# Gates ring widened and reordered, attention's first batch united ahead, scatter batches united with the next head tile

## The chip, the cores and the metric

One Trainium2 chip, one core. The metric is the device time in microseconds of one execution of the whole program, the median over several executions. The program is one fused kernel of nine stages; the change touches the last three of them: the gated node stage ("Gates", function `gated_nodes`), and the two halves of attention (function `attend`): a loop that gathers rows and computes logits ("the gathering loop"), and a loop that adds weighted rows into the output ("the scatter loop").

## The reference, cut to what matters

`x` has 50000 rows of 128, and there are 25000 edges `src`, `dst`. The last two layers are:

```python
# L2, its node part, on every node
z = sigmoid([h, agg] @ W_z + b_z)
r = sigmoid([h, agg] @ W_r + b_r)
h_tilde = tanh([r * h, agg] @ W_h + b_h)
new = (1 - z) * h + z * h_tilde            # then a residual, norm and score of each row
# L3, on every edge
h = x @ W
e = h[src] @ a[:128] + h[dst] @ a[128:]
att = softmax(e, axis=0)                    # over all 25000 edges
out = segment_sum(att[:, None] * h[dst], src, 50000)   # added onto the table
```

The scatter is a sum over equal `src`, so two edges with one `src` must not be added to the same row of the table by two writes in flight at once: a read-modify-write of one row that overlaps another loses an addition.

## The kernel before, in words

Every loop is written with `over_groups`: each engine has a list of parts with a delay, and in its round i it does, in the order of the list, each part for group i minus its delay. An engine runs its instructions strictly in order; between engines, semaphores count groups. So the order of the parts in a list, and their delays, are the schedule.

**Gates** (`gated_nodes`, lines 1985 to 2230) has 98 groups of 512 nodes. Per group: POOL cuts the edge sums out of a wide tile (L1136), PE turns them (L1147), ACT copies them (L1156), PE places them by node with a 0/1 matrix (L2157) that DVE makes (`mark`, L2073), ACT copies the result to `aT` (L2195, a ring of 2). PE multiplies for r (L2165, L2166), for z (L2169) and, still in the part `gates`, the first half of the candidate (L2172); the part `candidate` adds the second half (L2176). ACT takes the sigmoids (L2201, L2205) and the tanh (`bend`, L2211). DVE forms r*h (`reset_h`, L2078) and z (`add_z`, L2067). POOL mixes in three passes over a 128x512 tile (L2137, L2139, L2141). PE turns the result back (L2183), DVE adds the residual (`add`, L2086), takes statistics (`count` L2093, `measure` L2103), negates the mean (`centre`, L2110, L2111), ACT subtracts it (`above_mean`, L2219), and DVE weighs and sums (`weigh` L2118, `dot` L2122). SP issues all loads and the store of `above_rows` (L2047): before each round's store it issues the z load (L2038), which waits for `add_z` of the round before. `measure` may overwrite the ring of 3 `above` tiles only when that store, three groups back, has landed. The lists are:

```
DVE : add 6, weigh 8, count 6, mark 0, dot 8, measure 6, reset_h 2, add_z 2, centre 7
POOL: cut_out 0, mix 4
PE  : turn 1, gates 2, candidate 3, place_sums 1, turn_back 5
ACT : squash_z 3, bend 4, store 6, keep_rows 1, squash_r 2, sums_out 1, above_mean 7
```

**The gathering loop** (`attend`, first block) has 49 groups of 512 edges. POOL gathers four tiles of rows a group by indirect DMA (L2284). A `Lookup` finds a score per edge: DVE marks a lane matrix (L303), PE turns it (`turn_marks`, L327), ACT copies it to `markT` (`turned_marks`, L344), PE multiplies it with the score table (`look`, L335), DVE picks the column (L312). Beside it PE turns the gathered rows (`turn`, L2321), ACT copies them (`transposed`, L2342), PE multiplies by W (`multiply`, L2330), ACT keeps logits (L2346) and values (`keep_values`, L2348). PE's list: look -1, multiply 2, turn_marks -2, turn 1; ACT's: keep_values 3, turned_marks -2, transposed 1.

**The scatter loop** (`attend`, second block) has NB = 28 batches of TB = 7 tiles of 128 edges. Ahead of it stand the softmax's maximum and sum (a POOL all-reduce each, L2452 and L2454, and the exponential on ACT, L2438). Per batch DVE **unites** equal keys (`unite`): keys to float (L233), 7 comparisons of a key column with the batch's key row, 128 to 896 wide (L236), spare rows (L238), 7 products with a 0/1 mask that count earlier equal keys (L241), and the redirect (L244): a row that has an earlier twin goes to a spare row behind the table. Then DVE scales the messages (L2418), PE adds equal rows with 28 block products (L253, each is two instructions, so x56), ACT copies 896 columns (L2445), and POOL issues 7 indirect DMAs that add into `out` (L2463). POOL waits for all 7 of a batch to have landed before it issues the first of the next, since neighbouring batches may hold the same row.

Of the kernel before, what the change touches and what calls it, by code (L numbers as in the profile page):

```python
# [30 lines left out]
P = 128  # L31
# [103 lines left out]
class Shared:  # L135


    def __init__(self, nc, ctx):
# [3 lines left out]
        self.spare = self.keep("spare", [P, TB])  # L142
# [76 lines left out]
UNITE_STEPS = 5  # L219


def block_at(j, n):


    return j * (n + 1) // 2 * P


def unite(nc, sh, chain, eq, row, key, keyf, count, way, junk):

    chain.done(nc.vector.tensor_copy(keyf, key))  # L233
    for j in range(TB):
        at = block_at(j, j)
        last = nc.vector.tensor_scalar(eq[:, at:at + (j + 1) * P], row[:, 0:(j + 1) * P], keyf[:, j:j + 1], None, ALU.is_equal)  # L236
    chain.done(last)
    chain.done(nc.vector.tensor_tensor(way, sh.spare[:, :], keyf, ALU.subtract))  # L238
# [4 lines left out]
    chain.done(last)  # L243
    chain.done(nc.vector.scalar_tensor_tensor(way, count[:, :], 0.0, way, ALU.is_gt, ALU.mult))  # L244


def batch_sums(pe, out, eq, msg):


    for a in range(TB):  # L250
        for b in range(a, TB):
            at = block_at(b, b) + a * P
            last = pe.matmul(out(a), eq[:, at:at + P], msg[:, b, :], start=(b == a), stop=(b == TB - 1))  # L253
    return last
# [1726 lines left out]
def gated_nodes(nc, sh, so, tag, table, rows_turned, gate_part, wz, wr, wh, bz, br, bh, out, above_rows, wT, a_source):  # L1981
# [4 lines left out]
    with ExitStack() as ctx:  # L1986
# [4 lines left out]
        hT, z, z_part = ph.sb("hT", [P, R, GW]), ph.sb("z", [P, H, GW]), ph.sb("z_part", [P, H, GW])  # L1991
        aT, r, t = (ph.sb(n, [P, 2, GW]) for n in ("aT", "r", "t"))
# [19 lines left out]
        reset, gated, cand, cand_ready = (ph.sem(n) for n in ("reset", "gated", "candidate", "candidate_ready"))  # L2012
# [8 lines left out]
        def _(sp):  # L2021
# [5 lines left out]
            for first in range(NG * GW, PAD_ROW + 1, P):  # L2027
                rows = min(P, PAD_ROW + 1 - first)
                sp.dma_start(out[first:first + rows, :], sh.zeros[0:rows, 0:D]).then_inc(spare_cleared, 16)
# [21 lines left out]
            sp.wait_ge(spare_cleared, 16 * -(-(PAD_ROW + 1 - NG * GW) // P))  # L2051

        @block.vector
        def _(dve):
# [65 lines left out]
            def dot(g, s, k, back):  # L2120
# [3 lines left out]
                        (centre, 7), ring=R)  # L2124
# [20 lines left out]
        def _(pe):  # L2145
# [14 lines left out]
            def gates(g, s, k, back):  # L2160
# [5 lines left out]
                pe.matmul(psR[:, :], W["r"][:, 1, :], aT[:, s % 2, :], start=False, stop=True).then_inc(r_in, 1)  # L2166
                if back:
                    pe.wait_ge(z_summed, g)
                pe.matmul(psZ[:, :], W["z"][:, 1, :], aT[:, s % 2, :], start=True, stop=True).then_inc(z_in, 1)  # L2169
                if back >= 2:  # L2170
                    pe.wait_ge(cand_ready, g - 1)
                pe.matmul(psC[:, s % 2, :], W["h"][:, 1, :], aT[:, s % 2, :], start=True, stop=False).then_inc(gated, 1)  # L2172

            def candidate(g, s, k, back):
# [10 lines left out]
            over_groups(pe, NG, (spread.turn(pe), 1), (gates, 2), (candidate, 3), (place_sums, 1), (turn_back, 5), ring=R)  # L2185

        @block.scalar
        def _(act):
            act.wait_ge(weights_in, 128)

            def sums_out(g, s, k, back):
                act.wait_ge(spread.spread, g + 1)
                if back >= 2:
                    act.wait_ge(gated, g - 1)
                nc.scalar.activation(aT[:, s % 2, :], psA[:, :], ACT.Copy).then_inc(aT_ready, 1)  # L2195
# [37 lines left out]
def attend(nc, sh, tag, table, above_rows, w, wT, a_dst, sources, ends, src_rows, outside):  # L2233


    with ExitStack() as ctx:
# [3 lines left out]
        weight, spread = keep.sb("weight", [P, EG * T]), keep.sb("spread", [P, EG * T])  # L2240


        with ExitStack() as inner:
# [17 lines left out]
            def _(sp):  # L2261
# [3 lines left out]
                find.load(sp)  # L2265

# [21 lines left out]
            def _(dve):  # L2288
# [10 lines left out]
                over_groups(dve, EG, mark, choose, note, (note_spread, 1))  # L2299
                dve.wait_ge(rooted, 1)  # L2300
# [262 lines left out]
```

## Time and profile before

| what | value |
|---|---|
| median of 3 runs | 4420.47 us (4417.97 to 4423.18) |
| the profiled execution, its own time | 4419.1 us |
| its span in the trace | 4416.9 us |
| granted TensorE clock, mean | 0.921 |
| Gates, first to last `reset_h` (L2078) | 2880.6 to 3629.7 us |
| 3420 to 3600 us (Gates), busy in 180 us | PE 147.4, DVE 148.2, ACT 94.5, POOL 120.9 |
| 3680 to 3907 us (gathering), busy in 227 us | PE 209.8, DVE 157.0, ACT 73.4, POOL 171.2 |
| 4250 to 4350 us (scatter), busy in 100 us | PE 51.4, DVE 57.0, ACT 5.5, POOL 71.6 |

How to read it: the times of the trace are from the span's start; the whole execution is some 2 us longer than the span. Busy time of an engine counts its instructions alone, not waits. An fp32 matmul or transpose shows as two instructions (x8 is four of them). In a timeline row, the first number is the start, the second the duration, and the brackets hold the idle time before it and what ended it; "issue" is idle time that nothing recorded explains. Instructions of one engine overlap a little, so the spacing of starts is some 0.1 us less than the duration.

### The profile page before, as it was taken

The numbers are of one execution on the slowest core, as the hardware profiler recorded it, in microseconds if no ns is written. First come the engines' busy times: TensorE is split into PE (matmuls) and PEld (weight loads), VectorE is DVE, ScalarE is ACT, GpSimd is POOL, SyncE is SP. The second block draws the span as 40 slices with busy tenths as digits, with TensorE's granted clock in tenths as the row PEclk, the third lists the DMA queues.
The fourth block names the chain that finished last, engine by engine and source line by source line (L and its number), as shares of the span: only waits on it lengthen the run. The fifth ranks groups of instructions, "written<-read, shape, count | busy, mean of one in ns | idle before, by whom it ended". The sixth has DMA issues, their size and how long they took to land. (4 is left out here: it accounts for less than half of the span.)

```text
span 4416.9 us, 85622 instructions
## 1 busy us (share of the span) xinstructions
PE 3447.0 (78%) x18076; PEld 2395.4 (54%) x18076; DVE 3110.5 (70%) x11417; ACT 2028.6 (46%) x4453; POOL 2648.3 (60%) x3536
## 2 busy tenths in 40 slices
PE   4666476999899899777896999888888877965552
PEld 2332233888677799633684555554444445655542
DVE  8776676888554577667676888668888886676552
ACT  5776233888544333233334888755555552320000
POOL 0565575222376466677456777566666666747766
PEclk9898798999999999899997999999999998987776
DMA  0342112455599799611695666455555552224433
GB/s 16 98 89 63 46 51 65 156 162 164 183 327 323 258 316 317 226 51 51 234 336 171 207 212 211 172 179 183 184 183 183 183 179 56 53 65 59 55 51 28
DMA packets 453631, 679.02 MB, mean 154 GB/s; under 512 B 117182, under 2 KB 198376, under 8 KB 453430
## 3 DMA queue, kind: packets, MB, share of 16 engines
q1 hardware_dynamic: 324952, 484.08, 34.1%
q0 software_dynamic: 72128, 91.02, 9.9%
q10 hardware_dynamic: 56448, 102.79, 6.3%
q8 instruction: 36, 0.59, 0.1%
q14 instruction: 67, 0.55, 0.0%
HBM read 430.98 MB, written 246.63 MB: 153 GB/s over the span
## 5 line engine op out<-in xcount | busy, mean ns | idle before, releaser
L1136 POOL COPY nodes_cut<-sums_by_node 128x128 f32 x1568 | 478.0, 347 | 498.8 <-PE nodes_psK L1147 397.4
L1040 PE MATMUL edges_psS<-edges_own,edges_x 128*128 128x512 f32 (+3 forms) x1176 | 389.4, 480 | 199.5 <-issue 126.4
L1040 PEld LDWEIGHTS edges_psS<-edges_own,edges_x 128*128 128x128 f32 x1176 | 231.9, 207 | 415.4 <-issue 351.2
L1846 POOL DMA_INDIRECT edges_x<-x,edges_ends x392 | 375.1, 957 | 135.0 <-issue 111.3
L2463 POOL DMA_INDIRECT out<-attend_sum_sums,attend_sum_to x196 | 329.3, 1680 | 146.8 <-DMA out<-attend_sum_sums,attend_sum_to 68.7
L253 PE MATMUL attend_sum_psS<-attend_sum_msg,attend_sum_eq 128*128 128x128 f32 x1568 | 233.7, 323 | 206.5 <-DVE attend_sum_msg L2418 206.5
L253 PEld LDWEIGHTS attend_sum_psS<-attend_sum_msg,attend_sum_eq 128*128 128x128 f32 x1568 | 228.4, 237 | 211.8 <-DVE attend_sum_msg L2418 165.4
L707 POOL DMA_INDIRECT sorted_records<-spread_records,spread_to x196 | 192.4, 982 | 240.6 <-DVE spread_to L640 183.9
L1161 PE MATMUL nodes_psP<-nodes_sum_rows,nodes_place 128*128 128x128 f32 x2352 | 332.1, 284 | 0.0
L1156 ACT ACTIVATE nodes_sum_rows<-nodes_psK 128x512 f32<-128x512 f32 x392 | 232.9, 594 | 188.0 <-PE nodes_psK L1147 178.9
L1161 PEld LDWEIGHTS nodes_psP<-nodes_sum_rows,nodes_place 128*128 128x128 f32 x2352 | 286.6, 192 | 31.1 <-issue 21.1
L1147 PE MATMUL nodes_psK<-ident,nodes_cut 128*128 128x128 f32 x1568 | 241.8, 278 | 30.3 <-POOL nodes_cut L1136 21.4
L2137 POOL TENSOR_TENSOR nodes_t<-nodes_t,nodes_hT 128x512 f32<-128x512 f32 x98 | 124.4, 1269 | 231.3 <-ACT nodes_t L2211 231.3
L958 POOL DMA_INDIRECT edges_x<-h,edges_ends x196 | 189.5, 967 | 103.4 <-issue 55.8
L958 POOL DMA_INDIRECT edges_x<-in_x,edges_ends x196 | 192.6, 983 | 86.6 <-issue 59.1
L1124 DVE TENSOR_SCALAR nodes_place<-nodes_rank_row,lane_number 128x512 f32<-128x512 bf16 x294 | 145.3, 494 | 138.0 <-DMA nodes_rank_row<-rank_rows 125.5
L1069 ACT ACTIVATE edges_part<-edges_psS 128x512 f32<-128x512 f32 x147 | 87.8, 597 | 333.1 <-PE edges_psS L1040 326.8
L2284 POOL DMA_INDIRECT attend_x<-above_rows,attend_ends x196 | 186.8, 953 | 79.4 <-issue 59.6
L958 POOL DMA_INDIRECT edges_x<-x,edges_ends x196 | 195.0, 995 | 65.3 <-issue 58.8
L2445 ACT ACTIVATE attend_sum_sums<-attend_sum_psS 128x896 f32<-128x896 f32 x28 | 25.7, 917 | 402.1 <-PE attend_sum_psS L253 359.9
L2172 PE MATMUL nodes_psC<-nodes_aT,nodes_wh 128*128 128x512 f32 x196 | 109.5, 640 | 125.6 <-ACT nodes_t L2211 125.6
L1147 PEld LDWEIGHTS nodes_psK<-ident,nodes_cut 128*128 128x128 f32 x1568 | 184.8, 143 | 41.2 <-POOL nodes_cut L1136 19.9
(299 smaller groups left out, 9624.9 us busy)
## 6 DMA issues: line engine op xcount, KB each, us to landing
nodes_rank_row<-rank_rows SPq DMA_DIRECT2D x392, 128.0 KB
rows_turned<-edges_node_hT SPq DMA_DIRECT2D x98, 512.0 KB
nodes_hT<-rows_turned SPq DMA_DIRECT2D x196, 256.0 KB, 4.5
x<-nodes_new ACTq DMA_DIRECT2D x196, 256.0 KB, 4.7
above_rows<-nodes_above_mean SPq DMA_DIRECT2D x98, 260.0 KB, 4.3
h<-nodes_h ACTq DMA_DIRECT2D x98, 256.0 KB, 3.0
edges_node_x<-h SPq DMA_DIRECT2D x98, 256.0 KB, 4.5
near_rows<-edges_node_near SPq DMA_DIRECT2D x98, 256.0 KB
```

What stands on the lines that cost most here:

```text
L253: last = pe.matmul(out(a), eq[:, at:at + P], msg[:, b, :], start=(b == a), stop=(b == TB - 1))
L707: pool.indirect_dma_start(so.records, at, rec[:, s, j, :], None).then_inc(spread[s], 16)
L958: pool.indirect_dma_start(x[:, s, j, :], None, table, at).then_inc(gathered[s], 16)
L1040: i = pe.matmul(psS[:, s % 2, 0:w], x[:, s, j, :], own[:, s % 2, j, 0:w], start=j == T - 1, stop=j == 0)
L1124: nc.vector.tensor_scalar(self.place[:, s % 2, :], self.rank[:, s, :], self.so.lane_no[:, 0:1], None, ALU.is_equal).then_inc(self.placed, 1)
L1136: i = nc.gpsimd.tensor_copy(self.cut[:, s % 2, j * P:(j + 1) * P], self.so.sums[:, bass.ds(at, P)])
L1147: i = pe.transpose(self.psK[:, c], self.cut[:, s % 2, c], self.sh.ident[:, :])
L1156: nc.scalar.activation(self.rows[:, s % 2, :], self.psK[:, :], ACT.Copy).then_inc(self.rows_ready, 1)
L1161: return pe.matmul(out, self.place[:, s % 2, c], self.rows[:, s % 2, c], start=False, stop=last)
L1846: pool.indirect_dma_start(x[:, s, j, :], None, table, at).then_inc(gathered[s], 16)
L2284: pool.indirect_dma_start(x[:, s, j, :], None, above_rows, at).then_inc(gathered[s], 16)
L2463: pool.indirect_dma_start(table, at, sums[:, s, j * D:(j + 1) * D], None, compute_op=ALU.add).then_inc(landed, 16)
```

## The change

Host arrays: `src_by_tile` and `src_rows` get versions with the 7 tiles of each batch in reverse order (the head tile, the first by edge number, is last, index HEAD = 6), `spare` gets one more column, and the table 128 more spare rows (one more zero fill by SP in Gates).

```diff
 gated_nodes
-        aT, r, t = (ph.sb(n, [P, 2, GW]) for n in ("aT", "r", "t"))
+        aT ... = ph.sb("aT", [P, H, GW])            # H = 3
+        r, t = (ph.sb(n, [P, 2, GW]) for n in ("r", "t"))
 DVE's list
-            ... (reset_h, 2), (add_z, 2), (centre, 7)
+            ... (reset_h, 2), (add_z, 2), (centre, 6)
 PE: the first half of the candidate moves from gates to candidate, with its wait
             def candidate(g, s, k, back):
+                if back >= 2:
+                    pe.wait_ge(cand_ready, g - 1)
+                pe.matmul(psC[:, s % 2, :], W["h"][:, 1, :], aT[:, s % H, :], start=True, stop=False)
                 pe.wait_ge(reset, g + 1)
-            over_groups(pe, NG, (spread.turn(pe), 1), (gates, 2), (candidate, 3), (place_sums, 1), (turn_back, 5), ring=R)
+            over_groups(pe, NG, (spread.turn(pe), 1), (gates, 2), (turn_back, 5), (place_sums, 1), (candidate, 3), ring=R)
 ACT: sums_out waits for cand three groups back instead of gated two back
-            over_groups(act, NG, (squash_z, 3), (bend, 4), (store, 6), (spread.keep_rows(nc, act), 1), (squash_r, 2), (sums_out, 1),
-                        (above_mean, 7), ring=R)
+            over_groups(act, NG, (squash_z, 3), (bend, 4), (store, 6), (spread.keep_rows(nc, act), 1), (above_mean, 7),
+                        (squash_r, 2), (sums_out, 1), ring=R)

 attend, gathering loop
+                sp.dma_start(key[:, :], back_sources).then_inc(keys_in, 16)
+                sp.dma_start(first_row[:, :], flat[:, 0:BW].to_broadcast([P, BW])).then_inc(keys_in, 16)
 DVE, behind its loop and ahead of dve.wait_ge(rooted, 1)
+                dve.wait_ge(keys_in, 32)
+                nc.vector.memset(claimed[:, :], 0.0).then_inc(cleared, 1)
+                dve.wait_ge(cleared, 1)
+                unites = Chain(dve, united, UNITE_STEPS, passed)
+                unites.start(0)
+                unite(nc, sh, unites, first_eq, first_row, key[:, 0:TB], keyf[:, 0], ...)
-                over_groups(pe, EG, look, (multiply, 2), turn_marks, (turn, 1))
+                over_groups(pe, EG, look, (turn, 1), (multiply, 2), turn_marks)
-                over_groups(act, EG, (keep_values, 3), *find.scalar_parts(nc, act), (transposed, 1))
+                over_groups(act, EG, (transposed, 1), (keep_values, 2), *find.scalar_parts(nc, act))

 unite: also against the next batch's head tile
+HEAD = TB - 1
+UNITE_STEPS = 6
+PIECES = ((6, TB), (4, 6), (0, 4))
+        last = nc.vector.tensor_copy(keyf[:, TB:TB + 1], next_head)
+        last = nc.vector.tensor_scalar(eq[:, own:own + BW], row[:, 0:BW], keyf[:, TB:TB + 1], None, ALU.is_equal)
-    chain.done(nc.vector.tensor_tensor(way, sh.spare[:, :], keyf, ALU.subtract))
+    nc.vector.tensor_tensor(way[:, 0:HEAD], sh.spare[:, 0:HEAD], keyf[:, 0:HEAD], ALU.subtract)
+    chain.done(nc.vector.tensor_tensor(way[:, HEAD:TB], sh.spare[:, HEAD + odd:TB + odd], keyf[:, HEAD:TB], ALU.subtract))
+        nc.vector.tensor_tensor_reduce(junk[:, 0:BW], eq[:, own:own + BW], eq[:, own:own + BW],
+                                       1.0, 0.0, ALU.mult, ALU.add, after)
+    chain.done(nc.vector.tensor_tensor(count[:, HEAD:TB], count[:, HEAD:TB], now, ALU.add))

 attend, scatter loop: DVE's messages
+                    nc.vector.scalar_tensor_tensor(unclaimed[:, s:s + 1], claimed[:, s:s + 1], 0.0, weight[:, bass.ds(g * TB, 1)],
+                                                   ALU.is_equal, ALU.mult).then_inc(head_set, 1)
...
+                    nc.vector.tensor_scalar(msg[:, s, TB, :], ...)       # the next batch's head tile, not in the last batch
+                    dve.wait_ge(head_set, g + 1)
+                    nc.vector.tensor_scalar(msg[:, s, HEAD, :], ..., unclaimed[:, s:s + 1], None, ALU.mult).then_inc(msg_ready, 1)
 PE: three pieces, and the next head's messages added to each block of sums
+                    for n, (low, high) in enumerate(PIECES):
+                        for a in range(high - 1, low - 1, -1):
+                            for b in range(a, TB): ...               # 28 block products, as before
+                            if not ends_here: ...                    # and one with eq's own columns: 7 more
+                        i.then_inc(summed, 1)
 ACT: one copy a piece (128, 256, 512 columns) instead of one of 896; a warming Exp ahead
+                nc.scalar.activation(warm[:, :], sh.eps[:, :], ACT.Exp).then_inc(warmed, 1)
 POOL
                 def scatter(g, s, k, back):
-                    pool.wait_ge(sums_ready, g + 1)
-                    wait_apart(pool, msg_ready, 2 * (g + 1), passed)
-                    if back:
-                        wait_apart(pool, landed, g * 16 * TB, passed)
-                    for j in range(TB):
+                    pool.wait_ge(msg_ready, 2 * (g + 1))
+                    for j in range(HEAD, -1, -1):
+                        for n, (low, high) in enumerate(PIECES):
+                            if j == high - 1:
+                                wait_apart(pool, sums_ready, len(PIECES) * g + n + 1, passed)
+                        if j == HEAD - 1 and back:
+                            wait_apart(pool, head_landed[(s - 1) % R], (k + 1 if s else k) * 16, passed)
+                            wait_apart(pool, landed, g * 16 * HEAD, passed)
```

So the head tile's DMA of a batch is issued right behind the last DMA of the batch before, and only the other six wait for the landing. That is safe because rows of the head tile that also occur in the batch before are added there (they are "claimed"), get the weight zero in their own batch, and go to a spare row.

## Rows read from the trace of the kernel before

**Rows 1.** The waits, 2934 to 3618 us: engine, line, releaser: total us, times, longest
```profile
DVE nodes_above_mean L2103 <- issue: 74.2, 88, 1.6
```

**Rows 2.** The timeline of one Gates round: start, duration, engine, line, idle before
```profile
3336.50 0.68 DVE L2067 TENSOR_TENSOR nodes_z<-nodes_psZ,nodes_z_part 128x512 f32<-128x512 f32 x1
...
3337.37 0.98 ACT L2219 ACTIVATE nodes_above_mean<-nodes_new,nodes_minus_mean 128x128 f32<-128x128 f32 x3 [1.89 <-DVE nodes_minus_mean L2110]
...
3338.27 0.36 SPq L2047 DMA_DIRECT2D above_rows<-nodes_above_mean  x1
...
3342.67 1.28 POOL L2141 TENSOR_TENSOR nodes_t<-nodes_t,nodes_hT 128x512 f32<-128x512 f32 x1
...
3343.03 0.38 DVE L2103 BATCH_NORM_AGGREGATE nodes_above_mean<-nodes_stats 128x2 f32<-128x6 f32 x4 [0.97 <-issue]
...
3343.33 1.17 DVE L2078 TENSOR_TENSOR nodes_r<-nodes_r,nodes_hT 128x512 f32<-128x512 f32 x1
```

**Rows 3.** Line 2078 grouped (busy, mean ns), then single ones in the timeline
```profile
L2078 DVE TENSOR_TENSOR nodes_r<-nodes_r,nodes_hT 128x512 f32<-128x512 f32 x98 | 124.8, 1274 | 11.1 <-ACT nodes_r L2201 11.1
...
2934.40 1.32 DVE L2078 TENSOR_TENSOR nodes_r<-nodes_r,nodes_hT 128x512 f32<-128x512 f32 x1
...
3005.72 0.66 DVE L2078 TENSOR_TENSOR nodes_r<-nodes_r,nodes_hT 128x512 f32<-128x512 f32 x1
...
3618.23 1.26 DVE L2078 TENSOR_TENSOR nodes_r<-nodes_r,nodes_hT 128x512 f32<-128x512 f32 x1
```

**Rows 4.** The timeline of the gathering loop: an early look, then one whole round
```profile
3680.90 1.58 PE L335 MATMUL attend_psL<-score,attend_markT 128*128 128x392 f32 x4 [0.25 <-ACT attend_markT L344]
...
3905.69 1.05 PE L2330 MATMUL attend_psM<-attend_w,attend_hT 128*128 128x129 f32 x8
...
3906.58 0.60 PE L327 MATMUL attend_psE<-ident,attend_mark 128*128 128x128 f32 x4
...
3907.01 0.60 PE L2321 MATMUL attend_psT<-ident,attend_x 128*128 128x128 f32 x4
...
3907.21 0.60 ACT L344 ACTIVATE attend_markT<-attend_psE 128x512 f32<-128x512 f32 x1 [3.27 <-PE attend_psE L327]
...
3907.86 2.90 PE L335 MATMUL attend_psL<-score,attend_markT 128*128 128x392 f32 x8 [0.25 <-ACT attend_markT L344]
...
3908.24 0.62 ACT L2348 ACTIVATE attend_values<-attend_psM 128x512 f32<-128x512 f32 x1
```

**Rows 5.** The timeline between gathering loop and scatter loop
```profile
3921.30 1.38 DVE L2301 RECIPROCAL attend_spread<-attend_spread 128x196 f32<-128x196 f32 x1 [9.53 <-ACT attend_spread L2352]
...
3930.04 0.17 DVE L233 CAST attend_sum_keyf<-attend_sum_keys 128x7 f32<-128x7 int32 x1 [2.67 <-DMA attend_sum_key_row<-in_src_rows]
...
3931.81 1.28 ACT L2438 ACT_TABLE_LOAD   x1
...
3937.96 0.16 DVE L2399 RECIPROCAL attend_sum_inverse<-attend_sum_all_total 128x1 f32<-128x1 f32 x1
...
3940.21 8.16 PE L253 MATMUL attend_sum_psS<-attend_sum_msg,attend_sum_eq 128*128 128x128 f32 x56 [19.99 <-DVE attend_sum_msg L2418]
...
3962.81 1.56 POOL L2463 DMA_INDIRECT out<-attend_sum_sums,attend_sum_to  x1 [0.30 <-issue]
```

**Rows 6.** The timeline of the scatter loop: single indirect DMA issues on POOL
```profile
4065.63 1.55 POOL L2463 DMA_INDIRECT out<-attend_sum_sums,attend_sum_to  x1 [2.49 <-DMA out<-attend_sum_sums,attend_sum_to]
...
4073.33 2.33 POOL L2463 DMA_INDIRECT out<-attend_sum_sums,attend_sum_to  x1 [0.30 <-issue]
...
4218.16 1.99 POOL L2463 DMA_INDIRECT out<-attend_sum_sums,attend_sum_to  x1 [3.85 <-issue]
...
4408.76 1.55 POOL L2463 DMA_INDIRECT out<-attend_sum_sums,attend_sum_to  x1 [0.30 <-issue]
```

**Rows 7.** DVE groups by shape, 3925 to 4417 us: busy us, mean ns
```profile
L241 DVE CUSTOM_DVE_ANT_0 attend_sum_junk<-attend_sum_eq,before 128x896 f32<-128x896 f32 x28 | 30.4, 1086 | 0.0
...
L236 DVE TENSOR_SCALAR attend_sum_eq<-attend_sum_key_row,attend_sum_keyf 128x896 f32<-128x896 int32 x28 | 19.8, 708 | 0.0
```

More of the change, by code:

```diff
@@ L216, in normalise, with unite @@
     return last
-UNITE_STEPS = 5
+HEAD = TB - 1
+UNITE_STEPS = 6
+PIECES = ((6, TB), (4, 6), (0, 4))
 def block_at(j, n):
     return j * (n + 1) // 2 * P
-def unite(nc, sh, chain, eq, row, key, keyf, count, way, junk):
-    chain.done(nc.vector.tensor_copy(keyf, key))
+def unite(nc, sh, chain, eq, row, key, keyf, heads, count, way, junk, next_head, odd):
+    now, after = heads
+    own = block_at(TB, TB)
+    last = nc.vector.tensor_copy(keyf[:, 0:TB], key[:, 0:TB])
+    if next_head is not None:
+        last = nc.vector.tensor_copy(keyf[:, TB:TB + 1], next_head)
+    chain.done(last)
     for j in range(TB):
@@ L243, in unite @@
     chain.done(last)
+    if next_head is not None:
+        nc.vector.tensor_tensor_reduce(junk[:, 0:BW], eq[:, own:own + BW], eq[:, own:own + BW],
+                                       1.0, 0.0, ALU.mult, ALU.add, after)
+    chain.done(nc.vector.tensor_tensor(count[:, HEAD:TB], count[:, HEAD:TB], now, ALU.add))
     chain.done(nc.vector.scalar_tensor_tensor(way, count[:, :], 0.0, way, ALU.is_gt, ALU.mult))
[L247 to L254, printed above, removed]
 class Lookup:
@@ L2026, in _ @@
             sp.dma_start(A[:, :], a_source).then_inc(weights_in, 16)
-            for first in range(NG * GW, PAD_ROW + 1, P):
-                rows = min(P, PAD_ROW + 1 - first)
+            for first in range(NG * GW, PAD_ROW + 1 + P, P):
+                rows = min(P, PAD_ROW + 1 + P - first)
                 sp.dma_start(out[first:first + rows, :], sh.zeros[0:rows, 0:D]).then_inc(spare_cleared, 16)
@@ L2230, in _, with attend @@
                 act.wait_ge(stored[s], 16 * -(-(NG - s) // H))
-def attend(nc, sh, tag, table, above_rows, w, wT, a_dst, sources, ends, src_rows, outside):
+def attend(nc, sh, tag, table, above_rows, w, wT, a_dst, sources, ends, back_sources, src_rows, outside):
     with ExitStack() as ctx:
@@ L2405, in unite_edges @@
                 def unite_edges(g, s, k, back):
+                    dve.wait_ge(loaded[s], (k + 1) * 16)
+                    if not back:
+                        return
                     unites.start(g)
-                    dve.wait_ge(loaded[s], (k + 1) * 16)
                     if back >= 2:
-                        dve.wait_ge(summed, g - 1)
-                    unite(nc, sh, unites, eq[:, s % 2], row[:, s], key[:, bass.ds(g * TB, TB)], keyf[:, s], count, way[:, s], junk)
+                        dve.wait_ge(summed, len(PIECES) * (g - 1))
@@ L2412, in messages @@
+                    after = (s + 1) % R
+                    ends_here = isinstance(g, int) and g == NB - 1
+                    unite(nc, sh, unites, eq[s % 2], row[s], key[:, bass.ds(g * TB, TB)], keyf[:, s],
+                          (claimed[:, s:s + 1], claimed[:, after:after + 1]), count, way[:, s], junk,
+                          None if ends_here else key[:, bass.ds(g * TB + TB + HEAD, 1)], s % 2)
                 def messages(g, s, k, back):
                     if back == R:
-                        dve.wait_ge(landed, (g - R + 1) * 16 * TB)
```

112 lines of the change are left out of this document (70 added, 42 removed).

## The prediction

> **What bounds the kernel now.** I read the busy time by stretch first: Gates, gathering loop and scatter loop take 2880 to 4417 us, and in none of them is one engine full for the whole time, so each is a loop held by a chain through several engines. Then, in each, the timeline of one round, to find that chain.
>
> *Gates.* 87 rounds lie between the second and the last row of [rows 3]: (3618.23 - 2934.40) / 87 = 7.86 us a round. Two chains close on DVE's `reset_h` (L2078), and the reader is to see both in [rows 2]. The first is the lock step with POOL: POOL's third pass (L2141) ends at 3343.95, and `reset_h`, which has run since 3343.33, ends 0.55 later, at 3344.50; alone it takes 0.66 [rows 3], here 1.27 in the mean. Behind it come `add_z`, `centre`, and on ACT `above_mean`, which had idled 1.89 for `centre`; then z's sigmoid, the tanh, and POOL's three passes. The second chain goes through a DMA: `add_z` (3336.50) lets SP go on to the store of `above_rows` (3338.27), and DVE's `measure` starts at 3343.03, 4.76 later, after idle time put down to "issue". That idle time stands in all 88 rounds, 74.2 us in all [rows 1]; the one wait there that nothing else explains is the landing of that store. So `measure` starts when a DMA lands, and `reset_h` fills the rest up to POOL's beat.
>
> *Gathering loop.* (3907.86 - 3680.90) / 46 = 4.93 us a round. PE waits 0.25 ahead of each `look`, for ACT's copy of the turned marks [rows 4]. In PE's list `turn` stands between `turn_marks` and `look` and covers most of that copy.
>
> *Scatter loop.* From the last issue of batch 0 (3962.81, [rows 5]) to the last of batch 27 (4408.76, [rows 6]) a batch takes 445.95 / 27 = 16.52 us. POOL issues one DMA in 1.55 + 0.30 = 1.85, and between batches idles 2.49 for the landing [rows 6], so from the last issue of a batch to the next one pass 4.04. DVE, PE and ACT run batches ahead and don't count.
>
> **The change part by part.**
>
> *Gates: centre 7 to 6, above_mean behind keep_rows.* `above_mean` now finds a `centre` of the round before. ACT is idle when `add_z` ends and starts the sigmoid at once, not behind the four parts of `above_mean` (three take 0.98 [rows 2], so about 1.3). POOL's third pass, which ended 3343.95 - 3336.50 = 7.45 after the start of `add_z`, then ends at about 6.15; `reset_h` starts 3343.33 - 3336.50 = 6.83 after it. The lock step opens, with 0.7 to spare. What is late next is the landing: a round is 7.86 - 1.27 = 6.59 for everything but `reset_h`, plus `reset_h` alone at 0.66. I add 0.13 for POOL's copies that run beside it and for the same bytes in less time: 7.38, a gain of 0.48 x 87 = **-42 us**. Ends: the lowest price is `reset_h` at 0.66 and nothing else (-53); the highest is a `reset_h` that meets a whole pass, 1.28 + 0.55 = 1.83 in place of 1.27 (+49). I take the first end, nearly, since 0.7 us lie between the two.
>
> *Gates: the rest.* The candidate's first product moves behind others on PE, `turn_back` ahead of it, `aT` gets a third buffer. PE is busy 147.4 of 180 us, 6.4 a round, so it has 1 us left even at 7.38: nothing. If that cover were gone, it would cost up to one such product. The extra zero fill goes out ahead of SP's first loads: nothing.
>
> *Gathering loop: turn first on PE, turn_marks last.* Now nothing lies between `turn_marks` and the next `look` on PE, and on ACT the copy of the marks stands behind `keep_values`. Before, from the start of `multiply` to the next `look`: 3907.86 - 3905.69 = 2.17. After: `turn` ahead of it (0.43, the spacing of four transposes), `multiply` 1.05, 0.05 to wake ACT, logits and values about 0.56 (values 0.62, less overlap), the marks' copy 0.60, 0.05 to wake PE: 2.74 [rows 4]. That is 0.57 a round, x 46 = **+26 us**. POOL's gathers and DVE's lookups have slack at 5.5 and hide nothing more. Ends: only the uncovered `turn` (0.43, +20), or values in full length and slower wakes (0.75, +35).
>
> *Between the loops.* All from the start of the last `look`. DVE is through with its lookups 3.9 after it (it had idled 9.53 at 3921.30); the first unite took 3937.96 - 3930.04 = 7.9 [rows 5] and gets a comparison of 896 (0.71) and a product of 896 (1.09) [rows 7] and small ones, 10.0: it ends at 14.1. The reciprocal started at 3921.30 - 3907.86 = 13.4, so it is 0.7 late, though the gathering tail itself gets shorter by some 2. Gone behind it: the table load of 1.28, and DVE's unite between the sums of the softmax and the weights, 3.6 that POOL and ACT had been through with their part. With 0.3 for more messages PE, which started its sums at 3940.21 - 3907.86 = 32.35, starts them at 32.35 + 0.7 - 1.28 - 3.6 + 0.3 = 28.5. A block product takes 8.16 / 28 = 0.29: 2 for the head's piece, 7 for the second, 26 for the third, 35 x 0.29 = 10.2, end at 38.7; ACT and POOL's start about 1.3, then four issues, three spacings of 1.95 (1.85 and a tenth for DVE beside them): the last issue of batch 0 at 45.9, before 3962.81 - 3907.86 = 54.95. **-9 us**. Ends: -12 and -3 (POOL's second all-reduce may be what ended at 3937.96, not DVE).
>
> *Scatter loop.* Per batch one issue of the seven goes out inside the 4.04 of the landing: -1.85. The landing is of the six others and is waited for as before; the head's own is long in. More waits on POOL come with it, but they stand in its queue ahead of their issues. DVE gets 2.3 to 2.4 more a batch, some 12 of 14.9: it doesn't become the bound, PE's 10.2 neither. But DVE slows POOL's issues: the one that runs beside the products of up to 896 takes 2.33 in place of 1.55 [rows 6]. The new product of an eq tile with itself is one more of 896 elements, and it falls beside the last issue of the batch, which isn't hidden. I take +0.6. So -1.25 a batch, x 27 = **-34 us**. Ends: nothing of contention (-50), or two more such issues, 1.6, in every batch (-7). The skill prices this otherwise: by the Trainium skill, SBUF — State Buffer, section "Who interferes with whom", a DVE instruction with two SBUF inputs takes only the read side of the port that it shares with GpSimd, and writing descriptors would not feel it; by that the sum would be 16 us lower. The row of 2.33 speaks against it, and I go by the row.
>
> **Sum.** 4419.1 (the profiled execution; the median of the runs is 1.4 above it) - 42 + 26 - 9 - 34 = 4360; against the median, 4361.
>
> **The rivals.**
>
> *A, Gates gains nothing.* POOL's passes shift with the tanh, and `reset_h` may meet another one; or the landing takes 0.5 longer with the traffic packed denser. For it: two chains closed at once, and the 0.7 to spare hangs on one spacing. Against it: at 3005.72 `reset_h` took 0.66 in the midst of the loop [rows 3]. 4361 + 42 = 4403.
>
> *B, the gathering loop loses nothing*, since the shorter tail and ACT's order hide it: 4335. Against it: the 4.93 come out of the same sum to 0.01 (2.74 for `look`, 0.89, 0.60, 0.05, 0.60, 0.05).
>
> *C, the head's DMA delays the landing that it should hide in*, as it feeds the same queues: -1.85 given back, 4395. For it: one row only tells of landing, and nothing there was in flight behind.
>
> *D, slower: the comparisons starve the descriptors.* At 4218.16 an issue came after 3.85 idle [rows 6], just when DVE's chain of comparisons ended. It happened twice in 28 batches with the same phase as in the others. The chain gets 0.6 longer, and more of POOL's time lies beside it. If it took hold in every batch: 3.85 - 0.30 + 0.6 = 4.15 x 27 = 112, less the two there are (7): 4361 + 105 = 4466. It turns the sign from some 14 batches on. The same page and section of the Trainium skill names it as a rule: in its two-port modes DVE holds that port for the whole instruction and GpSimd can't write descriptors meanwhile; 26 of 28 batches here show no such stall.
>
> *E, the change doesn't do what it says*: the head waits for its sums, so it never goes out early. POOL is batches behind ACT, so only batch 1 could be so: 2 us, inside the forecast's range.
>
> **How the numbers follow.** My forecast 0.55 (own range 4335 to 4388), A 0.14, B 0.12, C 0.10, D 0.09. A measurement of this kernel tells 0.2%, 9 us. Slower is D alone, or A and C together: 0.10. Within 0.2% lie mixtures of A and C: 0.05. Range 4330 to 4405: it takes in B, A and C and leaves out D and the tails.
>
> **What would show it.** Gates: rounds of 7.4, `reset_h` near 0.7, idle time before `measure` still there and longer, none of ACT's before `above_mean`. Gathering: rounds of 5.5, and some 0.9 idle before `look`. Between: no table load, and a first issue about 31 us after the last `look`. Scatter: about 15 us a batch, one issue inside the landing, a last issue of 2.3 or more. Wrong, if Gates stays at 7.8, or a stall of 3.9 stands in most batches.

## The result and the profile after

The changed kernel takes 4316.49 us (median of 4 runs, 4314.46 to 4318.92), the kernel before 4421.83 beside it (4417.97 to 4424.49). The ratio is 0.9763, 95% interval 0.9746 to 0.978: 105 us faster, where 59 were forecast (-42 + 26 - 9 - 34), and 14 below the low end of the range. The profiled span is 4312.7 us.

Where it went, both spans cut at the same instructions:

| stretch | before | after | difference | forecast |
|---|---|---|---|---|
| up to the first `reset_h` | 2880.6 | 2887.4 | +6.8 | 0 |
| Gates, first to last `reset_h` | 749.0 | 679.5 | -69.5 | -42 |
| last `reset_h` to first `look` | 37.4 | 33.9 | -3.5 | |
| gathering, first to last `look` | 240.75 | 268.8 | +28.0 | +26 |
| last `look` to last issue of batch 0 | 54.95 | 46.9 | -8.05 | -9 |
| scatter, 27 batches | 445.95 | 384.7 | -61.25 | -34 |
| behind the start of the last issue | 8.2 | 11.5 | +3.3 | 0 |

The first row lies in code that the change hardly touches. All eleven kernels of this document have it in common, and in their traces it takes 2880.2 to 2906.5 us, so +6.8 tells nothing. The last row isn't the scatter: the last landing comes 3.2 us behind the start of the last issue in both kernels. What is longer is what POOL does behind it, one instruction, DRAIN, of 6.5 us in place of 4.1, and a second clearing of semaphores with its barrier, 0.8 us; the change holds some semaphores in an outer block. Why the DRAIN is longer is open.

**Gates.** A round is 7.135 us, 7.86 before. The waits from 2934 to 3560 us:

```profile
ACT nodes_z L2207 <- DVE nodes_z L2069: 259.7, 88, 3.4
DVE nodes_above_mean L2105 <- issue: 174.0, 88, 2.5
```

The wait of `measure` ([rows 1]: 74.2) has more than doubled. One round in the timeline, to be laid beside [rows 2]:

```profile
3336.84 0.68 DVE L2069 TENSOR_TENSOR nodes_z<-nodes_psZ,nodes_z_part 128x512 f32<-128x512 f32 x1
...
3337.55 0.72 ACT L2207 ACTIVATE nodes_z<-nodes_z,nodes_bz 128x512 f32<-128x512 f32 x1 [2.91 <-DVE nodes_z L2069]
...
3338.68 0.36 SPq L2049 DMA_DIRECT2D above_rows<-nodes_above_mean  x1
...
3341.68 1.27 POOL L2143 TENSOR_TENSOR nodes_t<-nodes_t,nodes_hT 128x512 f32<-128x512 f32 x1
...
3342.99 0.38 DVE L2105 BATCH_NORM_AGGREGATE nodes_above_mean<-nodes_stats 128x2 f32<-128x6 f32 x4 [1.92 <-issue]
...
3343.29 0.67 DVE L2080 TENSOR_TENSOR nodes_r<-nodes_r,nodes_hT 128x512 f32<-128x512 f32 x1
```

Line 2080 grouped (busy us, mean ns), beside [rows 3]:

```profile
L2080 DVE TENSOR_TENSOR nodes_r<-nodes_r,nodes_hT 128x512 f32<-128x512 f32 x98 | 71.0, 725 | 17.6 <-ACT nodes_r L2203 17.4
```

The sigmoid starts as soon as `add_z` is through, POOL's third pass starts 4.84 after `add_z` (6.17 in [rows 2]) and is over when `reset_h` starts, so `reset_h` takes 0.67 in place of 1.17. The store at 3338.68 and the `measure` at 3342.99 are 4.31 apart, in the mean of the 87 rounds 4.44 (4.57 before). The trace has the landing itself: `measure` starts 0.23 to 0.24 us behind it in each of these rounds (0.23 to 0.6 before). So the round closes over five pieces, mean us:

| piece of the round | before | after |
|---|---|---|
| start of `add_z` to the store's issue | 1.77 | 1.78 |
| the store's issue to `measure` | 4.57 | 4.44 |
| start of `measure` to `reset_h` | 0.30 | 0.30 |
| `reset_h` | 1.30 | 0.70 |
| its end to `add_z` (they overlap) | -0.08 | -0.08 |
| sum, and the round | 7.86 | 7.135 |

The landing was on this path before the change too, and nothing but `reset_h` and the landing has changed on it.

**Gathering loop.** A round is 5.64 (before 5.04). One round, to be laid beside [rows 4]:

```profile
3866.91 0.60 PE L2339 MATMUL attend_psT<-ident,attend_x 128*128 128x128 f32 x4
3867.35 1.06 PE L2348 MATMUL attend_psM<-attend_w,attend_hT 128*128 128x129 f32 x8
...
3868.51 0.59 ACT L2366 ACTIVATE attend_values<-attend_psM 128x512 f32<-128x512 f32 x1
3868.99 0.60 ACT L346 ACTIVATE attend_markT<-attend_psE 128x512 f32<-128x512 f32 x1
3869.65 2.90 PE L337 MATMUL attend_psL<-score,attend_markT 128*128 128x392 f32 x8 [0.81 <-ACT attend_markT L346]
```

From `turn` to the next `look` 2.74, just as worked out: PE stands 0.81 before each `look`, where it stood 0.25.

**Between the loops.** Beside [rows 5]: the first unite ends early enough, the exponential has no load of its table ahead of it, and the scatter's first issue goes out 32.0 after the last `look` (42.4 before).

```profile
3882.05 1.09 DVE L253 CUSTOM_DVE_ANT_0 attend_junk<-attend_first_eq 128x896 f32<-128x896 f32 x1
...
3883.45 1.38 DVE L2319 RECIPROCAL attend_spread<-attend_spread 128x196 f32<-128x196 f32 x1
...
3886.86 1.28 ACT L2477 ACT_TABLE_LOAD   x1 [6.16 <-PEq L177]
...
3895.57 0.46 ACT L2481 ACTIVATE attend_weight<-attend_logit,attend_sum_minus_top 128x196 f32<-128x196 f32 x1
...
3896.72 0.16 DVE L2415 RECIPROCAL attend_sum_inverse<-attend_sum_all_total 128x1 f32<-128x1 f32 x1 [7.23 <-POOL attend_sum_all_total L2500]
...
3901.68 2.19 POOL L2512 DMA_INDIRECT out<-attend_sum_sums,attend_sum_to  x1 [5.08 <-ACT attend_sum_sums L2490]
```

**Scatter loop.** A batch takes 14.25 us (16.52 before). POOL's issues in steady running, beside [rows 6]:

```profile
4061.34 1.92 POOL L2512 DMA_INDIRECT out<-attend_sum_sums,attend_sum_to  x1 [0.30 <-issue]
4063.56 1.62 POOL L2512 DMA_INDIRECT out<-attend_sum_sums,attend_sum_to  x1 [0.30 <-issue]
4065.69 1.55 POOL L2512 DMA_INDIRECT out<-attend_sum_sums,attend_sum_to  x1 [0.50 <-issue]
```

4061.34 is the last issue of a batch, 4063.56 the next one's head, and 4065.69 the first issue behind the landing wait. From the last issue to that one pass 4.35, much as the 4.04 of before, but now the head is inside it: the idle time of 2.49 has shrunk to 0.50 (median of the batches 0.61).

### The profile page after: what moved, and what is told of

It is laid out like the page before. It is cut to its first block and busy times, and to the rows that moved or that the text cites. A ratio compares the mean times of both kernels' runs of the same rounds, so it can differ in the third digit from the quotient of the medians.

```text
span 4312.7 us, 86974 instructions
## 1 busy us (share of the span) xinstructions
PE 3490.1 (81%) x18454; PEld 2417.7 (56%) x18454; DVE 3061.8 (71%) x11637; ACT 2040.5 (47%) x4510; POOL 2648.8 (61%) x3536
## 5 line engine op out<-in xcount | busy, mean ns | idle before, releaser
L1613 POOL TENSOR_TENSOR nodes_new<-nodes_new,nodes_b_last 128x512 f32<-128x512 f32 x98 | 124.6, 1271 | 120.0 <-DVE nodes_new L1603 94.3
L696 PE MATMUL spread_psL<-spread_table,spread_markT 128*128 128x392 f32 x392 | 163.4, 566 | 40.7 <-DVE spread_markT L614 25.5
L2207 ACT ACTIVATE nodes_z<-nodes_z,nodes_bz 128x512 f32<-128x512 f32 x98 | 70.7, 722 | 263.9 <-DVE nodes_z L2069 263.8
L314 DVE SCALAR_TENSOR_TENSOR attend_chosen<-columns,attend_column,attend_psL 128x392 f32<-128x392 f32 x196 | 121.3, 623 | 102.6 <-PE attend_psL L337 99.3
```

Source lines behind the costliest of these rows:

```text
L696: pe.matmul(psL[:, j, 0:NT], markT[:, s % 2, j * P:(j + 1) * P], table[:, s % 2, :], start=True, stop=True).then_inc(looked, 1)
```

## The experiments

Nine kernels. The kernel before, run beside them, had medians of 4424.59 us (experiments 1 to 4), 4419.34 (5 to 8) and 4423.53 (9), and the ratios are to these. The times below are medians of 4 to 10 runs. Where the text says "a steady batch", it is the median of the 27 batch periods, since a few batches are longer.

**1. Only the delay of `centre`, on the kernel before.**

```diff
-                        (centre, 7), ring=R)
+                        (centre, 6), ring=R)
```


> The kernel before with one edit in Gates: centre's delay 7 to 6. Theory (the lock step of reset_h with POOL's third pass, closed through centre and above_mean, held the round at 7.86 us): the round falls to the changed kernel's 7.14, reset_h to about 0.7, and the total by 63 to 70 us, to 4351 to 4358. Rival (PE's new order, the third aT buffer or above_mean's new place did it): the round stays near 7.86 and the total at 4420.

4351.92 us (4350.42 to 4355.59), ratio 0.984 (0.9823 to 0.9856). A round of 7.10, `reset_h` at 0.75:

```profile
L2078 DVE TENSOR_TENSOR nodes_r<-nodes_r,nodes_hT 128x512 f32<-128x512 f32 x98 | 73.5, 750 | 11.4 <-ACT nodes_r L2201 11.4
```

So the one digit gives all that Gates gained. PE's and ACT's new order and the third buffer of `aT` add nothing to it: 7.135 with them.

**2. The old order in the gathering loop, on the kernel after.**

```diff
-                over_groups(pe, EG, look, (turn, 1), (multiply, 2), turn_marks)
+                over_groups(pe, EG, look, (multiply, 2), turn_marks, (turn, 1))
-                over_groups(act, EG, (transposed, 1), (keep_values, 2), *find.scalar_parts(nc, act))
+                over_groups(act, EG, (keep_values, 3), *find.scalar_parts(nc, act), (transposed, 1))
```


> The changed kernel with the gathering loop's lists on PE and ACT as before (multiply, turn_marks, turn; keep_values 3, turned_marks, transposed 1). Theory (turn no longer covers ACT's copy of the marks, which costs 0.6 us a round and gives 2 back in the tail): rounds of 5.04 in place of 5.64, about 26 us less, 4290. Rival (the new order costs nothing by itself, the rounds are longer for another reason): no change, 4316.

4287.61 us (4278.24 to 4306.39), ratio 0.9685 (0.9668 to 0.9702), 29 below the kernel after. The profiled execution is the slowest one, by what lies ahead of Gates (2906.5 us); the stretches behind it can be compared. First to last `look` is 241.8 (268.8), and from the last `look` to the last issue of batch 0 46.88, as in the kernel after (46.90). The reorder costs what the term said, and nothing downstream pays it back: rival B falls.

**3. The store of `above_rows` ahead of SP's loads, on the kernel after.** It asks whether `measure` waits for the landing of that store.

```diff
-            over_groups(sp, NG, (load, 0), (load_res, 5), (keep_above, 9), ring=R)
+            over_groups(sp, NG, (keep_above, 8), (load, 0), (load_res, 5), ring=R)
```


> The changed kernel with SP's list in Gates as keep_above 8, load 0, load_res 5: the store of above_rows is issued about a round earlier. Theory (the round of 7.14 is closed through the landing of that store): measure no longer idles 2.0 us, the next limit is PE's or DVE's own work at 6.3 to 6.5 a round, the total falls by 55 to 70 us, to 4246 to 4261. Rival (the idle time before measure is something else): the round stays at 7.14, the total at 4316. A third way: reset_h meets POOL's passes again, the round ends between 6.6 and 7.5.

4229.4 us (4226.59 to 4238.47), ratio 0.9567 (0.955 to 0.9583): 87 below the kernel after, more than was expected. `measure` has no idle time left, and the busy times from 3300 to 3400 us (PE, PEld, DVE, ACT, POOL; then granted clock, DMA share and GB/s) show what bounds it now:

```profile
3300.00:3400.00 100.00, 99.79 (x423) 57.90 (x421) 91.14 (x262) 67.34 (x147) 88.19 (x113) 1.00 0.75 234
```

With three buffers, the store of a group has to land by the `measure` of three groups later. Counted through, the store at 3339.30 is that of group 69, and the `measure` of group 72 starts at 3351.69, 12.4 us later and not 4.4:

```profile
3339.30 0.35 SPq L2049 DMA_DIRECT2D above_rows<-nodes_above_mean  x1
3339.32 0.36 DVE L2105 BATCH_NORM_AGGREGATE nodes_above_mean<-nodes_stats 128x2 f32<-128x6 f32 x4
...
3346.45 0.37 DVE L2105 BATCH_NORM_AGGREGATE nodes_above_mean<-nodes_stats 128x2 f32<-128x6 f32 x4
...
3351.69 0.36 DVE L2105 BATCH_NORM_AGGREGATE nodes_above_mean<-nodes_stats 128x2 f32<-128x6 f32 x4
```

A round is 6.17 (median 6.06): PE is full. The idle time that the profile called "issue" was the landing of a store. Issued ahead of the loads the same store also lands sooner, 2.8 us behind its issue in the mean, in place of 4.2.

**4. The head waits for the landing like the others, on the kernel after.** It separates the early issue from all else that the scatter loop got.

```diff
-                        if j == HEAD - 1 and back:
+                        if j == HEAD and back:
```


> The changed kernel with the head tile's DMA behind the wait for the batch before's landing, all else of the scatter loop as changed. Theory (the early head is the whole of the steady gain, one issue of 1.85 to 2.2 us a batch): batches of 16.1 to 16.4 in place of 14.25, the total up by 50 to 57 us, to 4366 to 4373. Rival (part of the 2.27 us a batch that were gained came from the pieces and the new order of issues): batches of 15.0 to 15.6, up by 20 to 37.

4365.47 us (4359.16 to 4370.11), ratio 0.9865 (0.9849 to 0.9882). A batch takes 15.94: between the two expectations. The early head is worth 15.94 - 14.25 = 1.69 a batch. The other 0.57 comes with the rest of the change, though that adds work to DVE. By the trace, 0.40 of it is four long idle times between issues that are gone (10.8 us in all), and 0.15 shorter issues; experiments 7 and 9 follow both. What stands behind the last issue is 11.47 here too, so the +3.3 of the end isn't the early issue's.

**5. Experiments 2 and 3 together: the best version.**

> Kernel after, with SP's store of above_rows ahead of its loads in Gates and the old order of PE and ACT in the gathering loop. The two edits touch stages that run one after the other. My theory, that they add up: 4229.4 - (4316.5 - 4287.6) = 4200, with Gates' round at 6.17 and the gathering round at 5.04; between 4193 and 4208. Rival, that one stage takes up what the other gives (gathers or key loads that were hidden by the longer Gates now wait): 4215 to 4230.

4199.39 us (4192.34 to 4209.68), ratio 0.9492 (0.9471 to 0.9514). 4200 was expected; rounds of 6.19 and 5.04. It beats both kernels: 117 below the kernel after.

**6. `centre` and the store alone, on the kernel before.** It asks whether Gates' order and third buffer do anything once the landing is out of the way.

```diff
-                        (centre, 7), ring=R)
+                        (centre, 6), ring=R)
-            over_groups(sp, NG, (load, 0), (load_res, 5), (keep_above, 9), ring=R)
+            over_groups(sp, NG, (keep_above, 8), (load, 0), (load_res, 5), ring=R)
```


> Kernel before, with centre at 6 rounds instead of 7 and SP's store of above_rows ahead of its loads; PE's and ACT's order and the two buffers of aT in Gates stay old. Theory: with the landing gone the order starts to matter, the candidate's first product and above_mean stand in the way: a round of 6.45 to 6.6, total 4352 - (7.10 - 6.5) x 88 = 4299, between 4290 and 4308. Rival, that the centre's delay and the store's place are all of it and the rest of the edit in Gates does nothing even then: a round of 6.17, total 4352 - 0.93 x 88 = 4270, between 4262 and 4278.

4381.07 us (4375.4 to 4383.91), ratio 0.9904 (0.9883 to 0.9926): outside both expectations, and slower than experiment 1, which lacks the store's move. A round is 7.39. The row of the waits, 2934 to 3590 us, that wasn't there before:

```profile
DVE nodes_place L2073 <- DMA nodes_rank_row<-rank_rows: 194.9, 88, 3.2
```

The timeline of one round:

```profile
3344.33 1.26 ACT L2219 ACTIVATE nodes_above_mean<-nodes_new,nodes_minus_mean 128x128 f32<-128x128 f32 x4
...
3345.75 0.35 SPq L2047 DMA_DIRECT2D above_rows<-nodes_above_mean  x1
...
3346.32 0.33 SPq L1117 DMA_DIRECT2D nodes_rank_row<-rank_rows  x1
...
3351.19 0.49 DVE L2073 TENSOR_SCALAR nodes_place<-nodes_rank_row,lane_number 128x512 f32<-128x512 bf16 x1 [1.81 <-DMA nodes_rank_row<-rank_rows]
```

SP's wait for `above_mean` now stands ahead of its loads. In the old order ACT does `above_mean` last, behind `sums_out`, which waits for PE; the row of ranks goes out behind it, and DVE's `mark`, which waits for its landing, starts 4.87 after that issue. In experiment 3 ACT does `above_mean` ahead of `squash_r` and `sums_out`, the store goes out sooner, and the same wait is 42.4 us in all. I had counted what the order costs on PE and ACT and not what SP has queued behind the wait. So the rest of Gates' edit, worth nothing in the changed kernel, is worth 1.2 us a round with the store in front (7.39 against 6.17). That it is ACT's order, and not PE's or the third buffer, is read from the timeline; no run separates the three.

**7. One more product of 896, on the kernel before.** It asks for the +0.6 of the scatter term.

```diff
+    nc.vector.tensor_tensor_reduce(junk[:, own:own + BW], eq[:, own:own + BW], eq[:, own:own + BW],
+                                   1.0, 0.0, ALU.mult, ALU.add, sink[:, :])
     chain.done(nc.vector.scalar_tensor_tensor(way, count[:, :], 0.0, way, ALU.is_gt, ALU.mult))
```


> Kernel before, with one more product of two SBUF inputs and 896 elements (eq times itself into junk, its sum into a scratch) behind the series in every batch of the scatter loop; the output is not touched. It adds about 1.1 us of DVE work a batch, for which DVE has 6 us of slack, so only the effect on POOL's issues can show. My prediction's term: one more issue of 2.33 in place of 1.55 in most batches and the long stalls at least as frequent: +0.6 to +1.1 a batch, +16 to +30 us, so 4440 to 4455. Rival (what the issues beside the own product in the kernel after show, and what the skill's rule of the read side would give): 0 to +0.2 a batch, 0 to +5 us, so 4424 to 4430. Of the few stalls of 3.9 us: if they hang on the phase between DVE's chain and POOL, they stand at other issues than in the kernel before.

4421.31 us (4416.22 to 4426.88), ratio 1.0003 (0.9993 to 1.0012): it costs nothing, where my term says 16 to 30 us. A batch takes 16.49. And the products don't hide in the landing wait: 23 of the 28 run wholly beside an issue, 21 of them from 0.95 us behind the start of the very issue of 2.33:

```profile
4055.23 1.08 DVE L241 CUSTOM_DVE_ANT_0 attend_sum_junk<-attend_sum_eq,before 128x896 f32<-128x896 f32 x1
4055.40 2.33 POOL L2467 DMA_INDIRECT out<-attend_sum_sums,attend_sum_to  x1 [0.30 <-issue]
...
4056.36 1.09 DVE L245 CUSTOM_DVE_ANT_0 attend_sum_junk<-attend_sum_eq 128x896 f32<-128x896 f32 x1
```

That issue took 2.33 without the added product too. A product of 896 that starts when the issue is under way costs it nothing.

**8. Without the warming exponential, on the kernel after.**

```diff
-                nc.scalar.activation(warm[:, :], sh.eps[:, :], ACT.Exp).then_inc(warmed, 1)
```


> Kernel after, without the warming Exp at the start of the last stage. Theory: the table load of 1.28 comes back into the softmax chain between POOL's first all-reduce and the weights, all of it on the path: +1.3 us, 4317.8. Rival 1: the first unite's end or POOL's all-reduce covers it: +0 us. Rival 2: the warming's load is what made POOL's first all-reduce take 5.8 us behind the maximum instead of 4.2; then that falls to about 4.2 here and the total is the same within 0.3. A time tells little here (a measurement tells 9 us); the rows between the loops decide.

4313.6 us (4307.55 to 4327.02), ratio 0.9752 (0.973 to 0.9773): as expected, the time tells nothing. The timeline does:

```profile
3903.65 0.38 POOL L2497 PARTITION_ALL_REDUCE attend_sum_all_top<-attend_sum_top  x1 [27.07 <-issue]
...
3904.28 1.28 ACT L2480 ACT_TABLE_LOAD   x1
3905.57 0.46 ACT L2480 ACTIVATE attend_weight<-attend_logit,attend_sum_minus_top 128x196 f32<-128x196 f32 x1
```

The exponential starts 1.92 after the all-reduce, 0.65 in the kernel after: the table's 1.28 is on the path, as in the sum. The all-reduce still starts 5.45 us behind the start of the maximum (5.8 in the kernel after, 3.8 before), so the warming isn't what delays it. That delay of 1.6 to 2.0 us stays open.

**9. DVE's chain later, on the kernel before.** One product of constants ahead of the comparisons.

```diff
+    nc.vector.tensor_tensor_reduce(junk[:, 0:BW], sh.before[:, 0:BW], sh.before[:, 0:BW],
+                                   1.0, 0.0, ALU.mult, ALU.add, sink[:, :])
     chain.done(nc.vector.tensor_copy(keyf, key))
```


> Kernel before, with one product of constants (896 elements, some 1.1 us) ahead of the comparisons of every batch, so that DVE's chain of comparisons and of products comes 1.1 us later against POOL's issues. It asks what the rare idle times of 3.9 and 2.1 us between two issues hang on, which stand behind issues 13, 59, 112, 119 and 179 in the kernel before. Theory (case D of the prediction): on the comparisons that run just then; with another phase they go, or come at other places and in another number, as they did in the kernel with the waiting head. Rival: on the place in the run (data, count of issues): they stand at 112 and 119 with 3.7 to 4.0 again. By the same shift the product of 896 falls beside another issue or inside the landing wait: where it falls inside, the issue of 2.33 goes and a batch is 0.5 to 0.8 shorter (4400 to 4410); where it stays beside one, the time is that of before within 10 us.

4417.87 us (4410.43 to 4421.33), ratio 0.9983 (0.9973 to 0.9994): slightly less time with more work. A steady batch falls from 16.23 to 15.80, and the scatter stretch from 445.95 (445.0 to 445.95 in the four traces with the old loop and its old phase) to 437.1. The issues of 2.2 us and more go from 21 to 3. Nothing has changed for POOL but DVE's phase, and the shorter issues make up the whole difference. The long idle times don't move:

```profile
4222.70 1.55 POOL L2466 DMA_INDIRECT out<-attend_sum_sums,attend_sum_to  x1 [3.69 <-issue]
...
4242.16 1.90 POOL L2466 DMA_INDIRECT out<-attend_sum_sums,attend_sum_to  x1 [4.17 <-issue]
```

They stand behind issues 112 and 119 (counted from 0), as in the kernel before ([rows 6], 3.85 at 4218.16, behind 112). The comparisons now end 0.4 to 0.9 us ahead of the end of these idle times, 1.4 before, and no comparison at all runs beside those behind 59 and 179. So the rival holds against the theory: they don't hang on the comparisons, and case D had no mechanism under it. The place in the run isn't the whole cause either, since they are gone in experiment 4.

## Why the prediction was right in direction and wrong in size

The measured time lies outside the range. No stretch came out with the wrong sign; two terms were mis-sized, both too small a gain.

**Gates, -42 forecast, -69.5 measured.** The mechanism held: the lock step opened, `reset_h` fell, and the landing stayed as the bound. The term that failed is "7.38": 6.59 for all but `reset_h`, plus 0.66, plus 0.13 for POOL's copies and denser bytes. Measured is 7.135. `reset_h` fell by 0.60, as good as forecast (1.27 to 0.66). The 0.13 had the wrong sign: the leg through the landing didn't grow, it shrank from 4.57 to 4.44. Together 0.245 a round, 21 us. The landing itself takes 4.21 in place of 4.32, and 4.18 in experiment 1; why it is quicker with denser traffic no run here tells. The rest, -6.5, lies in the rounds ahead of and behind the 87 that I counted: there are 97. And my lower bound, -53, held `reset_h` alone to be variable; the chain's other link was treated as a constant without a row that showed it for more than one round.

**Gathering, +26 forecast, +28.0 measured.** Right, with one slip: the `look` at 3680.90 is the fourth, so [rows 4] hold 45 rounds of 5.04, not 46 of 4.93. What was offered as evidence, that 4.93 comes out of the sum "to 0.01", was therefore a coincidence: that sum is 0.11 short of the round. The difference of 0.57 a round doesn't rest on it (0.60 measured).

**Between the loops, -9 forecast, -8.05 measured.** Right, by parts that partly cancel. The sums on PE start 29.6 after the last `look` (28.5 forecast), since POOL's first all-reduce starts later; the first issue goes out at 32.0 (31), and the last of the batch at 46.9 (45.9).

**Scatter, -34 forecast, -61.25 measured.** The step that failed is "I take +0.6" for DVE's new product beside the issues; and four long idle times, 10.8 us in all, went away, for which the sum had no term. The stretch is the sum of 189 issues and of the idle time ahead of each, so it can be split without a remainder (us; the last two columns by batch):

| part | before | after | experiment 4 | experiment 9 | forecast | after - before |
|---|---|---|---|---|---|---|
| the 27 landing waits | 68.7 | 19.1 | 68.1 | 69.2 | -1.85 | -1.84 |
| the 162 other idle times | 60.2 | 49.4 | 49.4 | 60.6 | 0 | -0.40 |
| the issues, beyond 1.55 each | 24.1 | 23.2 | 20.1 | 14.4 | +0.6 | -0.03 |

The first row is the head in the landing, just as priced. Against experiment 4 it comes out as 1.69, since the issues are 3.1 us longer in the kernel after. In the second row, 60.2 is 162 times 0.30 and the four long idle times behind issues 59, 112, 119 and 179; in the kernel after and in experiment 4 all 162 are 0.30 or 0.31. Experiment 9 shows that DVE's phase isn't what removes them; what in the new loop does is open. So of the 27 us that the forecast missed, 17 are the +0.6 that didn't come, and 11 are a gain whose cause is not shown.

The issue of 2.33 stood in [rows 6], and I read it as "runs beside the product of 896". Laid side by side, the rows say more. The kernel before, where the product of 896 starts 0.17 ahead of the issue:

```profile
4073.16 1.08 DVE L241 CUSTOM_DVE_ANT_0 attend_sum_junk<-attend_sum_eq,before 128x896 f32<-128x896 f32 x1
4073.33 2.33 POOL L2463 DMA_INDIRECT out<-attend_sum_sums,attend_sum_to  x1 [0.30 <-issue]
```

The kernel after, where one product has 0.15 left to run and the new one, of the same length, starts 0.20 behind the issue and runs fully beside it:

```profile
4054.82 1.08 DVE L249 CUSTOM_DVE_ANT_0 attend_junk<-attend_sum_second_eq,before 128x896 f32<-128x896 f32 x1
4055.75 1.57 POOL L2512 DMA_INDIRECT out<-attend_sum_sums,attend_sum_to  x1 [0.30 <-issue]
...
4055.95 1.09 DVE L253 CUSTOM_DVE_ANT_0 attend_junk<-attend_sum_second_eq 128x896 f32<-128x896 f32 x1
```

So it isn't running side by side that costs, but being there first. An issue that starts inside a product lasts as long as the product still runs, plus 1.42, and never less than 1.55: 4073.16 + 1.08 - 4073.33 + 1.42 = 2.33. Over the eleven kernels 718 issues start inside a product, and 700 of them follow this to 0.06 us; most of the others start within 0.03 us of the product. One that starts ahead of the product takes no harm. So an added product doesn't add its price to each batch; it moves the phase. The form of the hold is read from traces. Two runs bear on it: the added products of experiment 7 begin behind the issue's start and cost nothing, and the shift alone of experiment 9 takes two fifths of the excess away (24.1 to 14.4).

I had set this row against the Trainium skill, SBUF — State Buffer, section "Who interferes with whom": a DVE instruction with two SBUF inputs takes only the read side that it shares with GpSimd. By that rule the sum would have been 16 us lower, and that was nearer, since the new product costs nothing; but the row of 2.33 is real, and products with two SBUF inputs do hold an issue up. The section also says: "Issue order, not op shape, decides who blocks." The 700 issues agree for one side. For the other the trace doesn't: a product of 896 that starts 0.2 us behind an issue takes 1.09 us, and three with no issue beside them (kernel before, experiment 7) 1.08 to 1.09. An indirect issue has offsets to read from SBUF (`to`), which may be the read that waits at its start: argued, no run separates it.

**The rivals.** A fell with experiment 1 (Gates gained, 7.10). B fell with experiment 2. C, the head's DMA delaying the landing, fell with the landing waits: they shrank by 1.84 a batch, of 1.85. D fell with the kernel after (no idle time over 0.31 from batch 1 on but the landing waits) and lost its mechanism with experiment 9. E fell: the head goes out early from batch 1 on (0.30 idle ahead of it).

**The range.** Its low end, 4330, lay just below rival B. I gave each price two ends and then let only one move at a time. All the low ends together are 4361 - 11 (Gates) - 16 (scatter) - 6 (gathering) - 3 (between) = 4325, still 9 above what was measured: for Gates and the scatter loop the ends themselves were too near. The chances had the right side: 0.85 on faster.

## What to carry to other kernels

Read the idle time that the profile gives to "issue" as a question for a DMA's landing, and look where its issue stands in the queue: one list's order was worth 87 us here, and its price showed only in the queue behind the new wait. When one engine delays another by holding something, measure where in the victim the hold begins before multiplying a price by a count; the phase decides, and added work can cost less than nothing (the scatter stretch of experiment 9). And when one loop's bound is removed, the other link is not a constant: give it its own ends, and move the ends of all terms together for the range.

## What the hardware showed that I had not expected

- An indirect issue on POOL that starts inside a DVE product waits for its end (rest + 1.42 us); one that starts 0.2 us ahead of it runs in 1.57 to 1.59, and the product beside it takes its usual 1.09.
- Idle times of 3.6 to 4.2 us stand behind issues 112 and 119 of the scatter (counted from 0, the first of batches 16 and 17), and of 2.1 to 2.3 behind 59 and 179, in all five kernels with the old scatter loop, whatever DVE does. In the six with the new one they are gone; with the early head, the landing wait behind 112 is 1.7 to 1.8 in place of 0.6. The cause is open.
- A store of 260 KB lands 4.2 us behind its issue when SP has issued its loads ahead of it, and 2.8 us when it goes first (kernel after, experiment 3).
- Behind the start of the last issue the kernels with the new scatter loop take 11.5 us to the end, the old ones 8.2, though the last landing is at 3.2 in both: 2.4 of it is a longer DRAIN on POOL.
